# Moving a routed sum from GpSimd to VectorE, and w_o ahead of the zeros, in a transformer layer on one core

## The chip, the cores and the metric

One core of a Trainium2 chip runs the kernel. Its engines are TensorE (PE, with its weight loads as PEld), VectorE (DVE), ScalarE (ACT), GpSimd (POOL) and SyncE (SP), which issues most DMAs. The metric is the device time of one execution in microseconds, the median of several runs.

## The reference, cut to what matters

The layer adds causal attention and a mixture of experts, both computed from the layer-normed input, to the input. There are 1024 tokens of 256 values (two sequences of 512), 16 heads of 128, 60 experts of which each token takes 4, and a shared expert that every token takes.

```python
xn = layernorm(x)                                  # x: (2, 512, 256)
out = x + attention(xn) + ffn(xn)
# attention: q, k, v = xn @ w + b per head; softmax(q k^T / sqrt(128), causal) @ v; all heads @ w_o + b_o
# ffn:
shared = (silu(gate) * up) @ se_down.T * sigmoid(xn @ shared_gate_w.T)
weights, sel = top_k(softmax(xn @ gate_w.T), 4)
sparse = sum over the 4 chosen experts e of  weights[e] * ((silu(xn @ w1_e.T) * (xn @ w3_e.T)) @ w2_e.T)
ffn = shared + sparse
```

## The kernel before, in words

**Precision.** Every float32 matrix product is done as three passes over a high and a low part. So each operand is first copied (high) and then subtracted (low). These copies and subtractions are the `..._high`, `..._low` and `..._split` functions.

**Three phases.** The first phase normalizes the tokens, computes the shared expert in 6 column chunks for each of the two sequences, and routes: each (token, choice) pair gets a slot in a DRAM table `x_slots`, sorted by expert. The second phase is a loop of steps `u` = 0 to 32. Step `u` does softmax and weighing of attention unit `u` (a unit is one head of one sequence, 32 in all), projects unit `u + 1`, adds the output of unit `u - 1` and, in steps 1 to 23, passes four of the 91 expert tiles of 128 slots through their expert. Tiles read `x_slots` and write `y_slots`, both in DRAM. The third phase is the steps from `MIXED_END` = 24 on, where no expert tile is left: attention goes on, and the expert rows are gathered back from `y_slots` and summed into `acc`.

**Queues.** Every engine runs a program of its own, in order, and waits for the others by semaphores. The order in each program is written by hand.

**The first phase on SP.** SP issues the loads of x, the gates and the shared weights, the first attention weights, and then 16 DMAs that fill `x_slots` with zeros (L323, 91 x 128 rows of 1 KB), the two biases (L324, L325) and all of `w_o` in two loads of 1 MB each into `x_t` and `y_sb` (L327). It goes on to the expert weights of the first 8 tiles. VectorE needs all of `w_o` for `bias_heads` (L1211, L1214), which multiplies the rows of `w_o` by the value bias between the chunks 7 to 11 of the shared expert. GpSimd does the low parts of the shared expert (`seup_split`, `sedn_split`, `hidden_split`, interleaved by hand), waits for all zeros to land (L492), and then issues 32 indirect DMAs, which scatter the normed tokens into `x_slots` (L488). SP waits for all 32 (L347) and loads the first tokens into `x_t` (L349); ScalarE waits for them too before the first expert weights (L992). TensorE's first step reaches the transposes of the first tile (`turn_tokens`, L784) after it has done the projection of unit 1, the transposes of unit 0 and the scores of unit 1.

**The third phase.** On GpSimd, step 24 gathers four rows per token for token tile 0 (`fetch`, L514: one indirect DMA for each of the four choices, 128 rows of 1 KB). Then `combine` multiplies each gathered tile by its weight (L525) and adds it up in `moe` (L528), issuing each gather of the next token tile as soon as its buffer has been read. It does one token tile in each of the steps 24 to 31. GpSimd also still splits the last attention weights there (L437, L439). VectorE, in step `UNITS - 2` = 30, waits for all of it and adds the eight tiles of `moe` to `acc`:

```python
            def add_moe(u):
                dve.wait_ge(summed, (TOPK - 1) * TT)
                dve.wait_ge(a_acc, 2 * u)
                for t in range(TT):
                    dve.tensor_tensor(acc[:, t, :], acc[:, t, :], moe[:, t, :], ALU.add).then_inc(total, 1)
```

VectorE's order in such a step is: low parts of the query and key of unit `u + 1` (L1250), low parts of the transposed weights (L1275), four adds of the output of unit `u - 1` (L1304), the largest scores of unit `u + 1` (L1258, L1263), the low part of the values of unit `u + 2` (L1268), here `add_moe` in step 30, and then `attended(u)` (L1287, L1289), which takes the weighed values out of PSUM bank `G1`. TensorE's projection of the next step's key goes to that same bank and waits for it (`pe.wait_ge(a_ot, u - 1)`, L651), after the projection of the query (L649).

Of the kernel before, what the change touches and what calls it, by code (L numbers as in the profile page):

```python
# [18 lines left out]
ALU = mybir.AluOpType  # L19
# [3 lines left out]
P = 128  # L23
# [54 lines left out]
def due(count):  # L78

    return not isinstance(count, int) or count > 0  # L80
# [25 lines left out]
def layer_kernel(nc, x, w_qk, w_v, w_o, b_v, b_o, gates, se_up, se_down, w_up, w_down, out):  # L106
    with ExitStack() as ctx:
# [3 lines left out]
        def sem(name):  # L111
            return ctx.enter_context(nc.semaphore(name))
# [36 lines left out]
        def sb1(name, shape, dt=F32):  # L149
            return region.enter_context(nc.sbuf_tensor(name, shape, dt))  # L150
# [5 lines left out]
        region = ExitStack()  # L156
        moe = sb1("moe", [P, TT, D])
        got = sb1("got", [P, 4, D])
        part = sb1("part", [P, D])
        region.close()  # L160
# [71 lines left out]
        def value(ap):  # L232
# [39 lines left out]
                                    "uph", "up", "dnh", "dn"))  # L272
        scaled, summed = sem("scaled"), sem("summed")

# [4 lines left out]
        a_rs, a_out, a_acc, pad_rdy = sem("a_rs"), sem("a_out"), sem("a_acc"), sem("pad_rdy")  # L279
        total = sem("total")  # L280

# [3 lines left out]
        def _(sp):  # L285
# [30 lines left out]
            load_o(1, 0)  # L316

            sp.wait_ge(const0, 1)
            flat = x_slots.rearrange("(p r) d -> p r d", p=P)
            for k in range(ZERO_PARTS):  # L320
                rows = slice(k * TILES // ZERO_PARTS, (k + 1) * TILES // ZERO_PARTS)
                count = rows.stop - rows.start
                sp.dma_start(flat[:, rows, :], zeros[:, None, :].to_broadcast([P, count, D])).then_inc(zeroed, 16)  # L323
            sp.dma_start(bvT[:, :], b_v).then_inc(ld_bias, 16)  # L324
            sp.dma_start(bo_sb[:, :], b_o.to_broadcast([P, D])).then_inc(ld_bias, 16)  # L325
            for g, buffer in enumerate((x_t, y_sb)):
                sp.dma_start(buffer[:, :, :], w_o[g * RING:(g + 1) * RING].rearrange("h p n -> p h n")).then_inc(ld_wo_all[g], 16)  # L327

# [54 lines left out]
            for t in range(TT):  # L383
                if t < QT:
                    sp.wait_ge(total, t + 1)
                else:
                    sp.wait_ge(a_acc, 2 * UNITS - 1 + (t - QT) // 2)
                sp.dma_start(out[t * P:(t + 1) * P, :], acc[:, t, :]).then_inc(out_st, 16)
# [3 lines left out]
        def _(pool):  # L392
# [69 lines left out]

            seup_split(0)
            seup_split(1)
            seup_split(2)
            hidden_split(0)
            seup_split(3)
            hidden_split(1)
            seup_split(4)
            seup_split(5)  # L470
            hidden_split(2)
            sedn_split(0)
            hidden_split(3)
            sedn_split(1)
            hidden_split(4)
            sedn_split(2)
            sedn_split(3)
            hidden_split(5)
            split_values(0)
# [30 lines left out]
            def fetch(t, j):  # L510

                if due(t):
                    pool.wait_ge(scaled, TOPK * (t - 1) + j + 1)
                pool.indirect_dma_start(  # L514
                    out=got[:, j, :], out_offset=None, in_=y_slots[:, :],
                    in_offset=bass.IndirectOffsetOnAxis(ap=slot[:, j, t:t + 1], axis=0)).then_inc(fetched[j], 16)

            def combine(t, j):
                k = TOPK * t + j
                sums_before = (TOPK - 1) * t + max(j - 1, 0)  # L520
                pool.wait_ge(fetched[j], 16 * (t + 1))
                if due(sums_before):
                    pool.wait_ge(summed, sums_before)
                into = moe[:, t, :] if j == 0 else part[:, :]
                pool.tensor_scalar(into, got[:, j, :], top[:, t, j:j + 1], None, ALU.mult).then_inc(scaled, 1)  # L525
                if j:
                    pool.wait_ge(scaled, k + 1)
                    pool.tensor_tensor(moe[:, t, :], moe[:, t, :], part[:, :], ALU.add).then_inc(summed, 1)  # L528

            def step(u, j, n):  # L530
                s = 4 * j - 4
                if j == 2 and exists(n + 1, NH // 2):
                    split_values(n + 1)
                    split_query_key(n + 1, 0)
                if j == 3 and exists(n + 1, NH // 2):
                    split_query_key(n + 1, 1)
                if j == 0 and 0 < n < NH // 2:
                    split_output(n, 0)
                if j == 1 and n > 0:
                    split_output(n, 1)  # L540
                for m in range(PER_STEP):
                    up_low(n, s + m + 3)
                    down_low(n, s + m + 2)
                if isinstance(u, int) and u == MIXED_END:

                    pool.wait_ge(e_up, TILES)
                    for k in range(RING // 2):
                        pool.wait_ge(y_st[k], 16 * ((TILES - 1 - 2 * k) // RING + 1))
                    for j_ in range(TOPK):
                        fetch(0, j_)  # L550
                if isinstance(u, int) and MIXED_END <= u < MIXED_END + TT:
                    t = u - MIXED_END
                    for j_ in range(TOPK):
                        combine(t, j_)
                        if t + 1 < TT:
                            fetch(t + 1, j_)

# [314 lines left out]
        def _(act):  # L872
# [187 lines left out]

            seup_high(2)
            seup_high(3)
            act.wait_ge(rt_shift, 1)
# [4 lines left out]
            shared_silu(0)  # L1068
            seup_high(4)
            shared_high(0)  # L1070
            shared_silu(1)
            seup_high(5)
            shared_high(1)
            for k in range(2, 5):
                shared_silu(k)
                sedn_high(k - 2)
                shared_high(k)
            shared_silu(5)
            sedn_high(3)
            shared_high(5)  # L1080
            first_value_high()
# [18 lines left out]
        def _(dve):  # L1100
# [190 lines left out]
            def add_output(u, j, g):  # L1291
                if g == 0:
                    dve.wait_ge(a_rs, u + 1)
                    if due(u):
                        dve.wait_ge(a_acc, 2 * u)
                    else:
                        dve.wait_ge(bias_add, TT)
                    if isinstance(u, int) and u == UNITS - 2:
                        dve.wait_ge(total, TT)
                dve.wait_ge(a_out, 2 * u + 1 + g)  # L1300
# [7 lines left out]

            def add_moe(u):
                dve.wait_ge(summed, (TOPK - 1) * TT)  # L1310
                dve.wait_ge(a_acc, 2 * u)
                for t in range(TT):
                    dve.tensor_tensor(acc[:, t, :], acc[:, t, :], moe[:, t, :], ALU.add).then_inc(total, 1)  # L1313

# [29 lines left out]
            def step(u, j, n):  # L1344
# [30 lines left out]
                if exists(u + 2, UNITS):  # L1375
                    values_low(u + 2, 1 - j // 2, j % 2, G0)
                if isinstance(u, int) and u == UNITS - 2:
                    add_moe(u)
                hidden(n, s + 3)
# [103 lines left out]
```

## Time and profile before

| | |
|---|---|
| median of 3 runs | 689.45 us (686.23 to 689.74) |
| the profiled execution | 689.51 us, span of its instructions 687.8 us |
| TensorE busy | 630.5 us, 92% of the span |
| VectorE busy | 474.4 us, 69% |
| ScalarE busy | 416.7 us, 61% |
| GpSimd busy | 466.8 us, 68% |
| mean granted TensorE clock | 0.96 of full speed |

The shares are means over the three phases, and the phases have different limits. What a change in one of them is worth is read in that phase: which engine or transfer the last wait is for. Times in the rows below count from the start of the span.

### The profile page before, as it was taken

Reading aid. Unit: us, or ns where it says so; the run is one execution under the profiler, and the core shown is the slowest. Engines: PE = TensorE matmul, PEld = TensorE weight load, DVE = VectorE, ACT = ScalarE, POOL = GpSimd, SP = SyncE. Lnnn points to the kernel's source line nnn. Section 1 sums busy time; section 2 is a strip of 40 time slices with the busy share of each in tenths; the row PEclk is TensorE's granted clock in tenths of the full one; section 3 lists DMA queues with packets and bytes.
Section 4 is the critical chain, followed back from the end, with each engine's and each line's share of the span. In section 5 each row is a group of like instructions: output and inputs, shape, how many; then the busy total and the mean of one; then the engine's idle time right before and its main releaser. Section 6 shows DMA issues by size and latency. Waiting matters only on the chain.

```text
span 687.8 us, 14281 instructions
## 1 busy us (share of the span) xinstructions
PE 630.5 (92%) x4189; PEld 569.2 (83%) x4189; DVE 474.4 (69%) x1097; ACT 416.7 (61%) x1046; POOL 466.8 (68%) x428
## 2 busy tenths in 40 slices
PE   7978699999999999999999999999999999999805
PEld 4866488999999989999899998999999998778704
DVE  5665747777777767777777777777777766767514
ACT  3521237777778767777777777778777754343400
POOL 3583775676767666687667765786666727999970
PEclk8899799999999999999999999999999999999955
DMA  4999936556555665565565666555652122111111
GB/s 169 293 346 317 326 116 195 169 164 207 177 164 162 180 188 174 177 172 174 173 184 170 176 186 182 171 149 172 204 175 75 38 70 78 47 40 47 43 50 38
DMA packets 73539, 109.01 MB, mean 158 GB/s; under 512 B 6401, under 2 KB 48321, under 8 KB 73481
## 3 DMA queue, kind: packets, MB, share of 16 engines
q1 hardware_dynamic: 70409, 99.97, 47.0%
q0 software_dynamic: 3072, 8.39, 3.8%
q8 instruction: 21, 0.34, 0.2%
q14 instruction: 37, 0.30, 0.1%
HBM read 79.24 MB, written 29.10 MB: 158 GB/s over the span
## 4 chain that ended last, share of the span: by engine, by line
PE 67%; POOL 13%; SPq 8%; issue 5%; DVE 3%; DMA 2%; ACT 2%; POOLq 0%; ACTq 0%; DVEq 0%
PE bank L565 57%; POOL got L514 5%; SPq L323 5%; PE bank L698 3%; POOL part L525 3%; PE bank L773 3%; PE bank L784 3%; POOL moe L528 2%; DMA y_sb<-w_o 2%; SPq L295 2%; POOL moe L525 1%; PE bank L682 1%; DVE acc L1313 0%; POOL wqk_r L439 0%; ACT wup_r L994 0%
## 5 line engine op out<-in xcount | busy, mean ns | idle before, releaser
L500 POOL TENSOR_TENSOR wup_r<-wup,wup_r 128x704 fp32r<-128x704 f32 x91 | 154.7, 1700 | 102.4 <-ACT wup_r L994 102.4
L507 POOL TENSOR_TENSOR wdn_r<-wdn,wdn_r 88x512 fp32r<-88x512 f32 x91 | 117.5, 1292 | 33.3 <-ACT wdn_r L1002 33.1
L565 PE MATMUL bank<-xnT_r,wqk_r 128*128 128x512 f32 x384 | 101.7, 403 | 7.6 <-DVE v_r L1268 6.6
L565 PE MATMUL bank<-wup_r,xT_r 128*128 128x352 f32 x546 | 106.1, 329 | 0.0
L939 ACT ACTIVATE prob<-bank,nmaxs 128x128 f32<-128x128 f32 (+3 forms) x128 | 67.1, 528 | 52.5 <-DVE nmaxs L1263 52.5
L565 PEld LDWEIGHTS bank<-wup_r,xT_r 128*128 128x128 f32 x546 | 88.0, 189 | 2.2
L565 PEld LDWEIGHTS bank<-xnT_r,wqk_r 128*128 128x128 f32 x384 | 69.0, 188 | 22.1 <-issue 8.4
L565 PE MATMUL bank<-wdn_r,hT_r 88*128 88x256 f32 x546 | 81.9, 286 | 0.0
L565 PE MATMUL bank<-kT_r,qT_r 128*128 128x256 f32 (+2 forms) x384 | 78.8, 333 | 1.2 <-DVE probT_r L1275 1.2
L565 PE MATMUL bank<-wo_r,oT_r 128*128 128x256 f32 x384 | 58.1, 293 | 20.2 <-DVE oT_r L1289 20.2
L565 PEld LDWEIGHTS bank<-wdn_r,hT_r 88*128 88x128 f32 x546 | 74.6, 190 | 2.1
L565 PE MATMUL bank<-probT_r,v_r 128*128 128x256 f32 (+2 forms) x384 | 73.0, 330 | 1.1 <-DVE acc L1304 1.1
L994 ACT ACTIVATE wup_r<-wup 128x704 fp32r<-128x704 f32 x91 | 72.5, 799 | 0.0
L565 PEld LDWEIGHTS bank<-wo_r,oT_r 128*128 128x128 f32 x384 | 53.1, 199 | 20.8 <-DVE oT_r L1289 20.8
L1258 DVE TENSOR_REDUCE nmax<-bank 128x1 f32<-128x128 f32 (+3 forms) x128 | 57.9, 482 | 13.2 <-PE bank L682 13.1
L565 PEld LDWEIGHTS bank<-probT_r,v_r 128*128 128x128 f32 x384 | 61.3, 193 | 5.8 <-issue 1.3
L1275 DVE TENSOR_TENSOR probT_r<-bank,probT_r 128x512 fp32r<-128x512 f32 (+1 forms) x96 | 53.6, 592 | 14.1 <-ACT probT_r L958 14.1
L1013 ACT ACTIVATE y_sb<-bank 128x256 f32<-128x256 f32 x91 | 35.0, 384 | 41.6 <-PE bank L565 40.9
L565 PEld LDWEIGHTS bank<-kT_r,qT_r 128*128 128x128 f32 x384 | 57.3, 190 | 2.7 <-issue 1.4
L1002 ACT ACTIVATE wdn_r<-wdn 88x512 fp32r<-88x512 f32 x91 | 56.6, 622 | 0.0
L1304 DVE SCALAR_TENSOR_TENSOR acc<-bank,rsum,acc 128x256 f32<-128x256 f32 x128 | 52.9, 474 | 2.7 <-PE bank L565 2.7
L565 PE MATMUL bank<-wv_r,xnT_r 128*128 128x256 f32 x384 | 53.2, 287 | 0.5 <-POOL wv_r L439 0.5
(149 smaller groups left out, 1218.7 us busy)
## 6 DMA issues: line engine op xcount, KB each, us to landing
wup<-w_up SPq DMA_DIRECT2D x91, 352.0 KB, 3.6
wdn<-w_down SPq DMA_DIRECT2D x91, 176.0 KB
x_t<-x_slots SPq DMA_DIRECT2D x45, 256.0 KB, 2.8
y_slots<-y_sb SPq DMA_DIRECT2D x45, 256.0 KB, 2.5
x_slots<-zeros SPq DMA_DIRECT2D x11, 768.0 KB, 8.5
wqk_in<-w_qk SPq DMA_DIRECT2D x16, 257.0 KB, 3.3
x_slots<-zeros SPq DMA_DIRECT2D x5, 640.0 KB, 8.0
wv_in<-w_v SPq DMA_DIRECT2D x8, 256.0 KB, 3.7
```

The source lines that it names most:

```text
L323: sp.dma_start(flat[:, rows, :], zeros[:, None, :].to_broadcast([P, count, D])).then_inc(zeroed, 16)
L500: pool.tensor_tensor(wup_r[:, LO, s % SPLITS, :], wup[:, s % RING, :], value(wup_r[:, HI, s % SPLITS, :]), ALU.subtract).then_inc(e_up, 1)
L507: pool.tensor_tensor(wdn_r[:, LO, s % SPLITS, :], wdn[:, s % RING, :], value(wdn_r[:, HI, s % SPLITS, :]), ALU.subtract).then_inc(e_dn, 1)
L514: pool.indirect_dma_start(out=got[:, j, :], out_offset=None, in_=y_slots[:, :], in_offset=bass.IndirectOffsetOnAxis(ap=slot[:, j, t:t + 1] ...
L565: ins = pe.matmul(out_, stationary(a), moving(b), start=first and m == 0, stop=last and m == 2)
L939: ins = act.activation(prob[:, P_AT[q]:P_AT[q] + keys], banks[S_BANKS[bank]][:, at:at + keys], ACT.Exp, bias=nmaxs[:, b, q:q + 1], scale=S ...
L994: act.activation(wup_r[:, HI, s % SPLITS, :], wup[:, s % RING, :], ACT.Copy).then_inc(e_uph, 1)
L1002: act.activation(wdn_r[:, HI, s % SPLITS, :], wdn[:, s % RING, :], ACT.Copy).then_inc(e_dnh, 1)
L1013: act.activation(y_sb[:, k, :], banks[Y_BANK][:, (s % 2) * D:(s % 2 + 1) * D], ACT.Copy).then_inc(e_yc, 1)
L1258: ins = dve.tensor_reduce(nmax[:, b, q:q + 1], banks[S_BANKS[bank]][:, at:at + (q + 1) * P], AX.X, ALU.max, negate=True)
L1275: dve.tensor_tensor(probT_r[:, LO, to:to + cols], banks[bank][:, 0:cols], value(probT_r[:, HI, to:to + cols]), ALU.subtract).then_inc(a_pt, 1)
L1304: ins = dve.scalar_tensor_tensor(out=to, in0=banks[(G0, G1)[g]][:, m * D:(m + 1) * D], scalar=rsum[:, j % 2, q:q + 1], in1=to, op0=ALU.mul ...
```

## The change: what it does

Three things are changed. VectorE multiplies each gathered tile by its weight and adds it to `acc` in one instruction, four for one token tile in each of the steps 24 to 31, between the low part of the values and `attended`; GpSimd only gathers, and waits for VectorE (`combined`) before it gathers into a buffer again; `moe`, `part`, `add_moe` and the semaphores `scaled`, `summed` and `total` are gone. SP issues the biases and `w_o` ahead of the zeros. GpSimd does all splits of the shared expert's weights ahead of the splits of its hidden values, and ScalarE's high parts are put in an order that serves this.

```diff
-        moe = sb1("moe", [P, TT, D])
-        got = sb1("got", [P, 4, D])
-        part = sb1("part", [P, D])
+        got = sb1("got", [P, TOPK, D])
...
+            sp.dma_start(bvT[:, :], b_v).then_inc(ld_bias, 16)
+            sp.dma_start(bo_sb[:, :], b_o.to_broadcast([P, D])).then_inc(ld_bias, 16)
+            for g, buffer in enumerate((x_t, y_sb)):
+                sp.dma_start(buffer[:, :, :], w_o[g * RING:(g + 1) * RING].rearrange("h p n -> p h n")).then_inc(ld_wo_all[g], 16)
             sp.wait_ge(const0, 1)
             flat = x_slots.rearrange("(p r) d -> p r d", p=P)
             for k in range(ZERO_PARTS):
...
-            sp.dma_start(bvT[:, :], b_v).then_inc(ld_bias, 16)
-            sp.dma_start(bo_sb[:, :], b_o.to_broadcast([P, D])).then_inc(ld_bias, 16)
-            for g, buffer in enumerate((x_t, y_sb)):
-                sp.dma_start(buffer[:, :, :], w_o[g * RING:(g + 1) * RING].rearrange("h p n -> p h n")).then_inc(ld_wo_all[g], 16)
...
             for t in range(TT):
-                if t < QT:
-                    sp.wait_ge(total, t + 1)
-                else:
-                    sp.wait_ge(a_acc, 2 * UNITS - 1 + (t - QT) // 2)
+                sp.wait_ge(combined, TOPK * (t + 1))
+                sp.wait_ge(a_acc, 2 * (UNITS - 2) if t < QT else 2 * UNITS - 1 + (t - QT) // 2)
                 sp.dma_start(out[t * P:(t + 1) * P, :], acc[:, t, :]).then_inc(out_st, 16)
...
-            seup_split(0)
-            seup_split(1)
-            seup_split(2)
-            hidden_split(0)
-            seup_split(3)
-            hidden_split(1)
...
-            sedn_split(3)
-            hidden_split(5)
+            for c in range(CHUNKS):
+                seup_split(c)
+            for k in range(4):
+                sedn_split(k)
+            for c in range(CHUNKS):
+                hidden_split(c)
...
             def fetch(t, j):
                 if due(t):
-                    pool.wait_ge(scaled, TOPK * (t - 1) + j + 1)
+                    pool.wait_ge(combined, TOPK * (t - 1) + j + 1)
...
-            def combine(t, j):
-                k = TOPK * t + j
-                sums_before = (TOPK - 1) * t + max(j - 1, 0)
-                pool.wait_ge(fetched[j], 16 * (t + 1))
-                if due(sums_before):
-                    pool.wait_ge(summed, sums_before)
-                into = moe[:, t, :] if j == 0 else part[:, :]
-                pool.tensor_scalar(into, got[:, j, :], top[:, t, j:j + 1], None, ALU.mult).then_inc(scaled, 1)
-                if j:
-                    pool.wait_ge(scaled, k + 1)
-                    pool.tensor_tensor(moe[:, t, :], moe[:, t, :], part[:, :], ALU.add).then_inc(summed, 1)
...
-                if isinstance(u, int) and MIXED_END <= u < MIXED_END + TT:
-                    t = u - MIXED_END
+                if isinstance(u, int) and MIXED_END <= u < MIXED_END + TT - 1:
                     for j_ in range(TOPK):
-                        combine(t, j_)
-                        if t + 1 < TT:
-                            fetch(t + 1, j_)
+                        fetch(u - MIXED_END + 1, j_)
...
-                    if isinstance(u, int) and u == UNITS - 2:
-                        dve.wait_ge(total, TT)
+                    if isinstance(u, int) and u >= MIXED_END:
+                        dve.wait_ge(combined, TOPK * (u - MIXED_END + 1))
...
-            def add_moe(u):
-                dve.wait_ge(summed, (TOPK - 1) * TT)
-                dve.wait_ge(a_acc, 2 * u)
-                for t in range(TT):
-                    dve.tensor_tensor(acc[:, t, :], acc[:, t, :], moe[:, t, :], ALU.add).then_inc(total, 1)
+            def combine(u, t):
+                dve.wait_ge(a_acc, 2 * u)
+                for j in range(TOPK):
+                    if j:
+                        dve.wait_ge(combined, TOPK * t + j)
+                    dve.wait_ge(fetched[j], 16 * (t + 1))
+                    dve.scalar_tensor_tensor(out=acc[:, t, :], in0=got[:, j, :], scalar=top[:, t, j:j + 1], in1=acc[:, t, :],
+                                             op0=ALU.mult, op1=ALU.add).then_inc(combined, 1)
...
-                if isinstance(u, int) and u == UNITS - 2:
-                    add_moe(u)
+                if isinstance(u, int) and MIXED_END <= u < MIXED_END + TT:
+                    combine(u, u - MIXED_END)
                 hidden(n, s + 3)
                 if now:
                     attended(u)
```

ScalarE's order in the first phase becomes: the high parts of all chunks of the shared gate and up weights, the two exponentials of the routing, and then the silu and high part of the hidden chunks 0 and 1 with the four high parts of the shared down weights between them.

## Rows read from the trace of the kernel before

**Rows 1.** The page: the chain of work that ended last, by engine.
```profile
PE 67%; POOL 13%; SPq 8%; issue 5%; DVE 3%; DMA 2%; ACT 2%; POOLq 0%; ACTq 0%; DVEq 0%
```

**Rows 2.** Waits from 566 us on: who waited for whom, total us, times, longest.
```profile
DVE acc L1313 <- POOL moe L528: 18.2, 1, 18.2
```

**Rows 3.** Timeline of VectorE, steps 25, 30 and 31: start us, us, instruction.
```profile
590.02 0.69 DVE L1268 TENSOR_TENSOR v_r<-bank,v_r 128x512 fp32r<-128x512 f32 x1 [1.53 <-ACT v_r L949]
590.63 0.68 DVE L1287 CAST oT_r<-bank 128x512 fp32r<-128x512 f32 x1
591.34 0.69 DVE L1289 TENSOR_TENSOR oT_r<-bank,oT_r 128x512 fp32r<-128x512 f32 x1
...
649.40 0.17 DVE L1263 TENSOR_SCALAR nmaxs<-nmax 128x4 f32<-128x4 f32 x1
667.76 2.77 DVE L1313 TENSOR_TENSOR acc<-acc,moe 128x256 f32<-128x256 f32 x8 [18.20 <-POOL moe L528]
670.45 0.68 DVE L1287 CAST oT_r<-bank 128x512 fp32r<-128x512 f32 x1
```

**Rows 4.** Timeline of TensorE, steps 26, 30 and 31.
```profile
590.86 3.05 PE L565 MATMUL bank<-xnT_r,wqk_r 128*128 128x512 f32 x12 [0.85 <-DVE v_r L1268]
...
647.92 2.17 PE L565 MATMUL bank<-probT_r,v_r 128*128 128x512 f32 x12
...
671.91 2.93 PE L565 MATMUL bank<-wo_r,oT_r 128*128 128x256 f32 x12 [18.74 <-DVE oT_r L1289]
675.90 3.86 PE L565 MATMUL bank<-probT_r,v_r 128*128 128x512 f32 x12 [1.06 <-DVE acc L1304]
```

**Rows 5.** Groups of instructions, 560 to 690 us: busy us, mean ns, idle before.
```profile
L514 POOL DMA_INDIRECT got<-y_slots,slot x32 | 32.5, 1015 | 15.6 <-issue 10.8 <-POOL moe L528 2.4 <-POOL moe L525 1.9
...
L1263 DVE TENSOR_SCALAR nmaxs<-nmax 128x4 f32<-128x4 f32 x8 | 3.6, 446 | 0.3
```

**Rows 6.** Timeline of VectorE, first phase: the bias sum over the heads.
```profile
71.50 0.35 DVE L1211 TENSOR_SCALAR bias_part<-x_t,bvT 128x256 f32<-128x256 f32 x1 [9.91 <-DMA y_sb<-w_o]
...
77.69 2.04 DVE L1214 SCALAR_TENSOR_TENSOR bias_part<-y_sb,bvT,bias_part 128x256 f32<-128x256 f32 x4
```

**Rows 7.** DMA issues: size of each, median us from issue to landing.
```profile
x_t<-x_slots SPq DMA_DIRECT2D x45, 256.0 KB, 2.8
...
got<-y_slots,slot POOLq DMA_INDIRECT x32, 2.8
```

**Rows 8.** Timeline of SP's queue, first phase: zeros, and the first token loads.
```profile
20.46 32.68 SPq L323 DMA_DIRECT2D x_slots<-zeros  x16
...
105.95 1.93 SPq L349 DMA_DIRECT2D x_t<-x_slots  x4
```

**Rows 9.** The tile x_slots, on GpSimd: duration ns min/median/max, first and last start.
```profile
L488 POOL DMA_INDIRECT x_slots<-xn,slot x32: 965/969/1341, 60.7 to 102.5; - x32
```

**Rows 10.** Timeline of GpSimd, first phase: the second scatter.
```profile
62.25 0.97 POOL L488 DMA_INDIRECT x_slots<-xn,slot  x1 [0.30 <-issue]
```

**Rows 11.** Timeline of TensorE: the shared expert resuming, and the first tile's transposes.
```profile
74.67 8.43 PE L565 MATMUL bank<-xnT_r,seup_r 128*118 128x512 f32 x24 [8.30 <-DVE s_hid_sb L1232]
...
110.48 0.39 PE L784 MATMUL bank<-ident,x_t 128*128 128x128 f32 x2
```

**Rows 12.** Stretches: busy us of PE, PEld, DVE, ACT, POOL; clock, DMA share, GB/s.
```profile
54.00:57.00 3.00, 3.00 (x20) 2.58 (x19) 2.90 (x8) 0.33 (x1) 0.00 (x0) 1.00 1.04 344
69.00:72.00 3.00, 0.00 (x0) 0.00 (x0) 0.46 (x2) 0.00 (x0) 2.39 (x3) 0.70 1.04 353
80.00:81.00 1.00, 1.00 (x5) 0.77 (x4) 1.00 (x3) 0.04 (x1) 1.00 (x1) 0.79 0.95 342
99.00:108.00 9.00, 6.48 (x42) 5.47 (x40) 6.29 (x16) 3.95 (x8) 3.52 (x4) 1.00 0.30 93
615.00:627.00 12.00, 11.27 (x73) 9.84 (x73) 8.53 (x19) 5.00 (x15) 10.82 (x14) 1.00 0.16 44
652.00:656.00 4.00, 1.17 (x10) 0.93 (x9) 0.00 (x0) 1.36 (x3) 3.69 (x5) 0.73 0.11 33
```

More of the change, by code:

```diff
@@ L272, in layer_kernel @@
                                     "uph", "up", "dnh", "dn"))
-        scaled, summed = sem("scaled"), sem("summed")
+        combined = sem("combined")
         a_q, a_k, a_v, a_qh, a_kh, a_vh, a_qs, a_ks, a_vs = (
@@ L279, in layer_kernel @@
         a_rs, a_out, a_acc, pad_rdy = sem("a_rs"), sem("a_out"), sem("a_acc"), sem("pad_rdy")
-        total = sem("total")
         block = ctx.enter_context(nc.Block())
@@ L461, in split_output @@
                 split(wo_in[:, h, :], wo_r[:, h, HI, :], wo_r[:, h, LO, :], 5 * n + 3 + h, split_o[h])
-            seup_split(0)
-            seup_split(1)
-            seup_split(2)
-            hidden_split(0)
-            seup_split(3)
-            hidden_split(1)
[L469 to L476, printed above, removed]
-            sedn_split(3)
-            hidden_split(5)
+            for c in range(CHUNKS):
[4 more added lines that the diff above has]
+                hidden_split(c)
             split_values(0)
@@ L1059, in step @@
                 tokens_high(n, s + 5)
-            seup_high(2)
-            seup_high(3)
+            for c in range(2, CHUNKS):
+                seup_high(c)
             act.wait_ge(rt_shift, 1)
@@ L1068, in _ @@
             shared_silu(0)
-            seup_high(4)
+            sedn_high(0)
             shared_high(0)
+            sedn_high(1)
             shared_silu(1)
-            seup_high(5)
+            sedn_high(2)
             shared_high(1)
-            for k in range(2, 5):
+            sedn_high(3)
+            for k in range(2, CHUNKS):
                 shared_silu(k)
-                sedn_high(k - 2)
                 shared_high(k)
-            shared_silu(5)
-            sedn_high(3)
-            shared_high(5)
             first_value_high()
```

## The prediction, made before the change was run

> **What bounds the kernel now.** I read the page first, then the chain of waits, then the timelines of the stretches where the chain leaves TensorE. The chain by engine gives TensorE 67%, GpSimd 13% and SP's queue 8% [rows 1]. The middle, steps 1 to 23, is TensorE's and the change does not touch it. GpSimd's share lies in the last phase and SP's at the front, and these two places the change edits.
>
> In the last phase the steps run at their own pace until step 30; there VectorE waits 18.2 us, once, for GpSimd's sum [rows 2]. It is free at 649.40 + 0.17 = 649.6 us and goes on with `attended(30)` only at 670.45 [rows 3]. TensorE's weighing, which `attended(30)` needs, ended at 647.92 + 2.17 = 650.1 [rows 4]. So GpSimd costs 670.45 - 650.1 = 20.4 us, and it costs them once; the seven steps ahead of it hide the rest.
>
> At the front two chains run side by side and meet at the first tile's transposes at 110.48 [rows 11]. One is the shared expert: VectorE idles 9.9 us for `w_o` before the bias sum [rows 6], and TensorE idles 8.3 us behind VectorE [rows 11]. The other is zeros, 32 scatters, token load: the zeros have landed when the first scatter starts at 60.7, and the last of the 32 starts at 102.5 [rows 9]; SP sees all landed at 105.95 [rows 8]; the token load takes about 2.8 [rows 7], which makes 108.75. The second chain is only 110.48 - 108.75 = 1.7 us behind the first. The reader is to see that the front has two nearly equal paths, and that shortening one alone gains nothing past the other.
>
> **The last phase, part by part.** Removed: the wait and the eight adds in step 30, 20.4 us as above.
>
> Added: four instructions of VectorE in each of the steps 24 to 31. The nearest row is the bias sum, the same kind of instruction in the same shape, from SBUF, each waiting for the one before: 4 take 2.04 us [rows 6]. Where they stand decides their price. In step 25 the low part of the values starts at 590.02, `attended` at 590.63 and its second half at 591.34 for 0.69, so bank G1 is free at 592.03 [rows 3]. TensorE starts the query at 590.86; query and key are 12 matmuls in 3.05 us, so the key would start at about 590.86 + 1.5 = 592.4 [rows 4]. It has 0.35 us to spare. With 2.04 us in front, G1 is free at 594.1, and the key is 2.04 - 0.35 = 1.7 us late. The key's low part, the transposed weights, the output adds and the scores stand behind it, and the step's circle closes through VectorE, so each step is 1.7 us longer. This holds for steps 24 to 29, after which there is no projection left: 6 x 1.7 = 10.2 us. In step 30 the combine takes 649.6 to 651.6 against 650.1, 1.5 us. In step 31 it lies beside the last weighing (2.17 us at the full clock, [rows 4]) and costs nothing; without that cover it would be 2.0. Bounds for all of this: 0, if the circle has slack that I do not see, and 8 x 2.04 = 16.3.
>
> Given back: a 128x4 operation (L1263) takes 0.17 us in step 30 but 0.45 in the mean of 8 [rows 3, 5] while GpSimd multiplies and adds. All eight stand on the circle: 8 x (0.446 - 0.170) = 2.2 us, if GpSimd's work was the cause; bounds 0 and 2.2, and I take 2.2, as little but gathers is left there.
>
> The gathers: one takes GpSimd 1.0 us and lands in 2.8 [rows 5, 7]. With 0.3 between them, as between the scatters [rows 10], four are issued in 5.2 us and are in by 8 us after the first buffer is read, within a step of 12 to 14 us. GpSimd's splits come behind them and are needed later in the step. I cost this at nothing; without that cover each step would wait for the excess.
>
> The clock: after the 18.7 us gap the last two outputs and the last weighing run at half clock: 3.86 us for the weighing against 2.17, and 2.93 for an output, which in that ratio would be 1.65 [rows 4]. All at full clock would give back 1.7 for the weighing, 1.2 for the last output and about 0.6 for the one before, which VectorE's adds overlap: 3.5 us. But the clock fell within 652 to 656 us (mean 0.73, [rows 12]), soon after TensorE's last work, and this end has more gaps than now. Between 0 and 3.5 I take half, 1.8.
>
> Sum: -20.4 + 10.2 + 1.5 - 2.2 - 1.8 = -12.7 us.
>
> **The front, part by part.** Moved ahead of the zeros: two loads of 1 MB, a bias tile of 128 KB and one of 8 KB, 2.23 MB and four issues on SP's queue. Behind them wait 16 zero DMAs, for them GpSimd's 32 scatters, and for these SP's token loads and ScalarE's first expert weights. While the zeros are written the DMA engines are full (share 1.04 at 344 GB/s, [rows 12]); 2.23 MB at 344 GB/s are 6.5 us. Bounds: 0, if loads and zero writes do not hold each other up, and 11, the time from the zeros' landing at 60.7 to the end of VectorE's wait for `w_o` at 71.5 [rows 6, 9], in which scatters ran too. I take 6.5.
>
> The Trainium skill (DMA: Bandwidth & Descriptors, section "Queues, rings and completion order") has each DMA engine consume the descriptors of one issuing queue in ring order. No row here shows whether a write would pass a load, but by that rule it does not, and the delay would be the bytes' own time, the 6.5 taken.
>
> The scatters: 965 ns at the least and 1,341 at most [rows 9]. With the bias sum done earlier some of the slow ones may become fast; from 60.7 to 102.5 they take 41.8 us for 31 intervals, and at 0.97 + 0.30 us [rows 10] it would be 39.4. Of these 2.4 us I take 1.0; bounds 0 and 2.4.
>
> The shared expert gets its `w_o` some 10 us earlier. That brings TensorE to the first tile at about 100 instead of 110.48, where it then waits for the tokens. So the gain is lost but for the 1.7 us by which the zeros' chain was behind. The order of the splits is in the same chain, so I cost it at nothing too: it is hidden behind the scatters.
>
> The wait has a price of its own. When TensorE idled 8.3 us from about 66.4, the clock fell (mean 0.70 in 69 to 72), and after resuming at 74.67 it came back at about 80.4 (mean 0.79 in 80 to 81) [rows 11, 12]. 5.7 us at half clock do 2.9 us of full work. Now it idles some 14 us before the tokens, so the same falls on the first tile's work: 2.9, bounds 0 and 2.9.
>
> Sum: +6.5 - 1.7 - 1.0 + 2.9 = +6.7 us. Bounds: -1.7 (zeros not delayed) and 11 - 1.7 + 2.9 = +12.2.
>
> **Together.** -12.7 + 6.7 = -6.0 us. The profiled execution took 689.51 us with a span of 687.8; the median of the runs is 689.45, so the sum holds for both: 683.5 us.
>
> **The rivals.** *A, the zeros are not delayed.* For it: the trace has no load queued ahead of zeros. Against: the engines are full [rows 12]. The front then gives -1.7, in all -14.4: 675.1.
>
> *B, the zeros are delayed by the full 11 us and no scatter gets faster.* For it: that is what `w_o` took behind them; against, scatters shared those 11 us. +12.2 - 12.7 = -0.5: 689.0, no change.
>
> *C, the combine costs no step time.* For it: VectorE idles 1.53 us in each step before the values [rows 3]; against, the instructions stand behind that gap, not in it. -22.9 + 6.7 = -16.2: 673.3.
>
> *D, slower: the clock falls in steps 24 to 30.* TensorE would have 0.85 + 1.7 = 2.5 us of idle time in each, with the query's projection between the two parts [rows 4]. One stretch speaks against it: 99 to 108 us, with 6.48 of 9 us busy, stayed at 1.00 [rows 12]; the last steps have some 11.3 us of busy time in 12 [rows 12], and 11.3 in 13.7 would still be above that. If it fell, the matmuls of a step, at least 10 of these 11.3 us, would take 20, against 13.7: 6 us more in six steps, +36 on the forecast, 720 us. It decides as soon as one step in two falls. The Trainium skill (TensorE: Matmul & The Clock Gate, section "HAM oscillation — how this bites in real kernels") tells of matmul loops that fall back to the low clock at each wait; that is this rival, and the stretch above did not do so.
>
> **How the numbers follow.** About 0.5% (3.4 us, 686.0) is what a measurement of this kernel can tell from no change. My forecast has 0.60, of it 0.55 under 686.0 and 0.05 within the bound; A 0.13; C 0.08; B 0.13, of it 0.09 within and 0.04 slower; D 0.03; 0.03 stays for other things within the bound. Faster: 0.55 + 0.13 + 0.08 = 0.76; same 0.05 + 0.09 + 0.03 = 0.17; slower 0.04 + 0.03 = 0.07. The range goes from 674.5, which takes in A, to 689, which takes in most of B. The forecast's own range is 679 to 687.5.
>
> **What the profile after would show.** Right: VectorE never waits 18 us in step 30; combines of about 0.5 us an instruction between L1268 and L1287's places; TensorE idle 1.7 us in the middle of each projection of steps 25 to 30, which last 13.7 us; the first scatter at 67 instead of 60.7; the bias sum without a wait near 61; TensorE idle 10 to 14 us before the first tile, which comes at about 114, then half clock. Wrong: a first scatter at 61 or at 71 (A, B), steps of 12 us (C), a granted clock under 1 in the last steps (D), or a combine that waits for a gather.

## The result, and the profile after

The kernel after takes 683.88 us (median of 9 runs, 682.7 to 686.17), the kernel before beside it 689.32 (9 runs, 686.23 to 690.31): ratio 0.9931, 95% interval 0.9913 to 0.9950, or 5.4 us. The profiled execution took 683.72 us with a span of 682.0, 5.8 us less than the one before. The last phase gained 12.65 us of it (from the start of step 24's query projection to the end, 121.5 before, 108.85 after), and up to that projection 6.85 were lost (566.30 to 573.15). These two figures belong to one pair of executions; the experiments below put both halves lower.

The chain of waits, by engine, answers to [rows 1]: GpSimd falls from 13% to 5%, VectorE rises from 3% to 10%.

```profile
PE 65%; DVE 10%; SPq 8%; issue 5%; POOL 5%; ACT 3%; DMA 2%; ACTq 0%; DVEq 0%
```

Waits from 566 us on, against [rows 2]: the 18.2 us are gone. GpSimd now waits 49 us for VectorE's sums, which costs nothing, as the gathers still land in time; TensorE waits 1.6 to 1.7 us, once a step, for the attended values.

```profile
POOL got L500 <- DVE acc L1285: 49.1, 14, 7.7
...
PE bank L536 <- DVE oT_r L1258: 11.6, 8, 1.7
```

VectorE in step 25, and in steps 30 and 31, against [rows 3]: the four multiply-adds (L1285) stand between the values and the attended copies.

```profile
598.30 0.69 DVE L1237 TENSOR_TENSOR v_r<-bank,v_r 128x512 fp32r<-128x512 f32 x1 [1.53 <-ACT v_r L920]
598.90 2.04 DVE L1285 SCALAR_TENSOR_TENSOR acc<-got,top,acc 128x256 f32<-128x256 f32 x4
600.86 0.68 DVE L1256 CAST oT_r<-bank 128x512 fp32r<-128x512 f32 x1
601.58 0.69 DVE L1258 TENSOR_TENSOR oT_r<-bank,oT_r 128x512 fp32r<-128x512 f32 x1
...
665.35 0.17 DVE L1232 TENSOR_SCALAR nmaxs<-nmax 128x4 f32<-128x4 f32 x1
665.43 2.05 DVE L1285 SCALAR_TENSOR_TENSOR acc<-got,top,acc 128x256 f32<-128x256 f32 x4
667.39 0.69 DVE L1256 CAST oT_r<-bank 128x512 fp32r<-128x512 f32 x1
...
672.48 2.05 DVE L1285 SCALAR_TENSOR_TENSOR acc<-got,top,acc 128x256 f32<-128x256 f32 x4
```

TensorE, against [rows 4]: the projection is cut in two by the wait. Its query half starts every 13.75 us (585.38, 599.13 and so on). In this execution both last weighings are at the full clock.

```profile
585.38 1.64 PE L536 MATMUL bank<-xnT_r,wqk_r 128*128 128x512 f32 x6 [0.61 <-DVE v_r L1237]
...
599.13 1.63 PE L536 MATMUL bank<-xnT_r,wqk_r 128*128 128x512 f32 x6 [0.61 <-DVE v_r L1237]
602.42 1.64 PE L536 MATMUL bank<-xnT_r,wqk_r 128*128 128x512 f32 x6 [1.66 <-DVE oT_r L1258]
...
663.87 2.18 PE L536 MATMUL bank<-probT_r,v_r 128*128 128x512 f32 x12
...
672.59 2.18 PE L536 MATMUL bank<-probT_r,v_r 128*128 128x512 f32 x12 [2.03 <-DVE acc L1273]
```

The group that answers to L1263 of [rows 5], the small VectorE instruction ahead of the softmax: 171 ns for 446.

```profile
L1232 DVE TENSOR_SCALAR nmaxs<-nmax 128x4 f32<-128x4 f32 x8 | 1.4, 171 | 0.3
```

The front. The bias sum starts without a wait, at 60.76 for 71.50 [rows 6]. SP issues the zeros from 26.90 for 20.46 [rows 8]; they have landed when the first scatter starts, at 69.02 for 60.7 [rows 9]. TensorE then stands idle for 15 us before the first tile, at 115.11 for 110.48 [rows 11]. Here are SP's queue, GpSimd and TensorE. The row of 13.25 us is the issue of the second load of the shared down weights, which has to wait behind the first.

```profile
4.18 13.25 SPq L292 DMA_DIRECT2D sedn_in<-se_down  x1
...
22.44 4.42 SPq L318 DMA_DIRECT2D y_sb<-w_o  x1
26.90 33.55 SPq L324 DMA_DIRECT2D x_slots<-zeros  x16
```

```profile
69.02 1.60 POOL L474 DMA_INDIRECT x_slots<-xn,slot  x1 [20.33 <-DMA x_slots<-zeros]
```

```profile
115.11 0.69 PE L755 MATMUL bank<-ident,x_t 128*128 128x128 f32 x2 [15.22 <-DMA x_t<-x_slots]
115.44 2.91 PE L536 MATMUL bank<-wv_r,xnT_r 128*128 128x256 f32 x12
```

Stretches, with the columns of [rows 12] (the last three are granted clock, DMA share and GB/s): the shared down weights' load, w_o's loads, the zeros, the work behind the first tile, and two steps of the last phase.

```profile
9.00:18.00 9.00, 8.10 (x56) 6.76 (x56) 7.44 (x19) 6.44 (x13) 4.20 (x4) 1.00 0.15 53
...
21.00:30.00 9.00, 4.90 (x21) 3.58 (x20) 3.31 (x10) 3.41 (x7) 2.73 (x3) 0.98 1.03 266
35.00:60.00 25.00, 22.93 (x165) 19.77 (x164) 18.63 (x38) 6.84 (x13) 9.81 (x11) 0.93 1.04 351
...
115.00:118.00 3.00, 2.89 (x14) 2.90 (x15) 0.42 (x1) 1.19 (x5) 2.59 (x2) 0.50 0.95 291
...
640.00:653.00 13.00, 10.96 (x70) 9.44 (x71) 9.72 (x22) 4.51 (x13) 5.08 (x6) 1.00 0.15 42
653.00:667.00 14.00, 10.79 (x66) 8.74 (x64) 11.53 (x26) 5.50 (x17) 4.74 (x5) 1.00 0.25 76
```

The stretch with w_o's loads moves 266 GB/s at a share of 1.03, the zeros 351 at 1.04: full engines do not mean one rate. The 266 are not w_o's alone, as other weights are still arriving: the kernel before, with no w_o ahead, moves 253, 233 and 246 GB/s in the three microseconds from 21 to 24, with the engines full too.

### The profile page after: what moved, and what is told of

It reads as the page before. It is cut to its first block, busy times and chain, and to the rows that moved or that the text cites. A ratio compares the mean times of both kernels' runs of the same rounds, so it can differ in the third digit from the quotient of the medians.

```text
span 682.0 us, 14265 instructions
## 1 busy us (share of the span) xinstructions
PE 623.2 (91%) x4189; PEld 561.1 (82%) x4189; DVE 479.4 (70%) x1121; ACT 416.7 (61%) x1046; POOL 415.1 (61%) x372
## 4 chain that ended last, share of the span: by engine, by line
PE 65%; DVE 10%; SPq 8%; issue 5%; POOL 5%; ACT 3%; DMA 2%; ACTq 0%; DVEq 0%
PE bank L536 55%; POOL x_slots L474 5%; SPq L324 4%; PE bank L669 3%; PE bank L744 3%; PE bank L755 3%; DVE acc L1273 2%; SPq L292 2%; DVE probT_r L1244 2%; DVE nmax L1227 2%; DMA x_slots<-zeros 2%; DVE acc L1285 1%; ACT prob L910 1%; PE bank L653 1%; DVE oT_r L1258 1%
## 5 line engine op out<-in xcount | busy, mean ns | idle before, releaser
L536 PE MATMUL bank<-xnT_r,wqk_r 128*128 128x512 f32 x384 | 103.1, 404 | 16.1 <-DVE oT_r L1258 10.1
L536 PE MATMUL bank<-probT_r,v_r 128*128 128x256 f32 (+2 forms) x384 | 71.5, 325 | 2.0 <-DVE acc L1273 2.0
L500 POOL DMA_INDIRECT got<-y_slots,slot x32 | 31.4, 980 | 63.9 <-DVE acc L1285 49.1
L536 PE MATMUL bank<-wo_r,oT_r 128*128 128x256 f32 x384 | 55.7, 285 | 1.5 <-DVE oT_r L1258 1.5
```

The source lines that it names most:

```text
L500: pool.indirect_dma_start(out=got[:, j, :], out_offset=None, in_=y_slots[:, :], in_offset=bass.IndirectOffsetOnAxis(ap=slot[:, j, t:t + 1] ...
L536: ins = pe.matmul(out_, stationary(a), moving(b), start=first and m == 0, stop=last and m == 2)
```

## The experiments

Theory: the last phase gains some 12.7 us and the front gives back about half, by two separate mechanisms. Rival: one of them is nothing, and the 5.4 us are the other alone.

**Each half alone.** The first kernel has the new sum with the old front; the second has the new front with the old sum.

```diff
 # e1: from the kernel after
-            (bvT, bo_sb, w_o loads ahead of the zeros)
+            (behind them, and the splits in the old order)
 # e2: from the kernel before
+            (bvT, bo_sb, w_o loads ahead of the zeros, splits first; GpSimd's combine kept)
```

> The sum on VectorE alone: w_o goes back behind the zeros and the splits of the shared expert back into their old order; the last phase stays as changed. Theory (the last phase gave 12.7 us and the front took 6.9 of it back): 689.3 - 12.7 = 676.6 us, the first scatter at 60.7 us, the first tile's transposes at 110.5, and from the last expert tile to the end the same 109 us as in the changed kernel. Rival (the front's changes cost nothing, and the last phase gave only 5.5): 683.9 us.

> The two front changes alone: w_o ahead of the zeros and the shared splits first, with GpSimd's sum and VectorE's eight adds as before. Theory: the first scatter at 69 us, TensorE idle for about 15 us before the first tile, 689.3 + 6 to 7 = 695.5 to 696.5 us. Rival 1 (the front's changes cost nothing): 689.3 us. Rival 2 (w_o some 10 us earlier is a gain of its own): 679 to 683 us.

Measured: 678.12 us, ratio 0.9844 (0.9821 to 0.9867), and 694.19, ratio 1.0082 (1.0058 to 1.0105). By their medians against 688.78 for the kernel before measured beside them, -10.7 and +5.4 add up to -5.3. The front is a loss on its own, and no part of it is needed by the sum. Both halves are smaller than the theory had them (676.6, and 695.5 to 696.5). In the profiled execution of the first kernel, its slowest, the first tile comes at 113.61 and not at 110.5: there SP is held for 15.63 us behind the load of the shared down weights, where it is 13.29 in the kernel before.

**Which part of the front.** The kernel after, with w_o and the biases behind the zeros; the splits stay first.

```diff
-            (bvT, bo_sb, w_o loads ahead of the zeros)
+            (behind the zeros)
```

> The changed kernel with only w_o and the biases put back behind the zeros; the splits of the shared expert stay first. Theory (the front's loss is the bytes of w_o in the queue of the zeros, and the splits' order is worth nothing): as the kernel with the whole front undone, 676.6 us within 1 us. Rival (the order of the splits is what costs, through VectorE's routing work that waits for the hidden splits): 683.9 us, as the changed kernel.

Measured: 677.72 us (676.88 to 678.57), ratio 0.9845 (0.9822 to 0.9868), like the first kernel with the old splits. So the order of the splits is worth nothing that can be seen, and the front's price is w_o's place. Its first scatter starts at 60.88, and TensorE reaches the first tile without a wait:

```profile
110.21 0.39 PE L755 MATMUL bank<-ident,x_t 128*128 128x128 f32 x2
```

**Where the sum stands.** The kernel after, with each step's four multiply-adds behind the attended copies.

```diff
-                    combine(u, u - MIXED_END)
                 hidden(n, s + 3)
                 if now:
                     attended(u)
+                    combine(u, u - MIXED_END)
```

> The changed kernel with the four multiply-adds of a token tile moved behind the copies of the weighed values out of bank G1, in each step; the front stays as changed. Theory (the price is where they stand: they hold bank G1, for which TensorE's key projection waits; behind it VectorE had 1.28 us and then 0.6 us idle): steps 25 to 30 take 11.9 to 12.2 us instead of 13.75, TensorE's wait of 1.64 us in the middle of the projection is gone, but the last tile's sum then stands ahead of the last output adds (0.8 us): 683.9 - 11.3 + 0.8 = 673.4 us. Rival (VectorE's 2.04 us are on the step's circle wherever they stand): 683.9 us.

Measured: 675.17 us (674.12 to 675.61), ratio 0.9803 (0.9779 to 0.9826), 8.7 us under the changed kernel. From step 25 on, steps are 11.86 to 11.87 us but for two (12.26 and 12.23, one with a 0.93 us wait for a weight split that now comes behind the gathers), and the projection is one run of 12 matmuls again. The expected 673.4 was missed by 1.8: 0.7 of it lies in the two longer steps (72.29 us from the first to the seventh projection, where 80.99 - 5 x 1.88 would be 71.6), the rest at the end, where the last sum stands ahead of the last output adds and the last matmuls are at the low clock. Here are TensorE, then VectorE.

```profile
645.17 3.04 PE L536 MATMUL bank<-xnT_r,wqk_r 128*128 128x512 f32 x12 [0.58 <-DVE v_r L1237]
...
661.91 3.12 PE L536 MATMUL bank<-probT_r,v_r 128*128 128x512 f32 x12 [2.19 <-DVE acc L1273]
666.54 2.93 PE L536 MATMUL bank<-wo_r,oT_r 128*128 128x256 f32 x12 [1.51 <-DVE oT_r L1258]
```

```profile
666.40 2.04 DVE L1285 SCALAR_TENSOR_TENSOR acc<-got,top,acc 128x256 f32<-128x256 f32 x4
668.64 1.74 DVE L1273 SCALAR_TENSOR_TENSOR acc<-bank,rsum,acc 128x256 f32<-128x256 f32 x4 [0.20 <-DVE acc L1285]
```

**The sum placed by what it delays.** Behind the copies in steps 24 to 29, ahead of them in 30 and 31; w_o behind the zeros.

```diff
+                if UNITS - 2 <= u < UNITS:
                     combine(u, u - MIXED_END)
                 ...
                     attended(u)
+                if MIXED_END <= u < UNITS - 2:
+                    combine(u, u - MIXED_END)
```

> The changed kernel with w_o and the biases loaded behind the zeros again, and the sum of a token tile (four multiply-adds) issued behind the two copies of the attended values in steps 24 to 29, but ahead of them, as in the changed kernel, in steps 30 and 31. Theory: the sum costs what it holds up (1.88 us a step from 24 to 29, since the release of the bank that the next projection writes is queued behind it), and in steps 30 and 31 it lies beside TensorE's weighing when it stands ahead. Then the steps are 11.87 us again, six times 1.88 us less than with w_o behind alone (677.7): 666.4 us, or 667 with one late weight split of 0.7 us. Rival: what the placement behind the copies gives is bounded by the end, as with all sums behind (675.2 us), since VectorE's total work is the same: 674 to 676 us.

Measured: 667.53 us (666.84 to 668.85), ratio 0.9695 (0.9676 to 0.9713): 10.2 us under the kernel with w_o behind alone, as the step price says. The rival's figure was badly chosen: the 675.2 us it leans on have w_o ahead, and without those 6.2 us it would be 669.0. Against that the median decides weakly. The end is 2.1 us shorter than with all sums behind (25.94 us from the seventh projection on, where it was 28.03), but nearly all of this is the clock: the last weighing takes 2.17 us and the last output 1.70, where they took 3.12 and 2.93. Two later kernels with the same end have 3.52 and 1.69, and 2.60 and 2.93, so it is not shown that the place in steps 30 and 31 brings this.

**What holds the zeros.** SP sits 13 us behind the first load of the shared down weights, 118 partitions wide, while 0.15 of the transfer engines' time is used (9 to 18 us, above). The kernel after, with the sums placed as in the run before, and that load cut in two; w_o stays ahead.

```diff
-            sp.dma_start(sedn_in[:, 0:5, :], se_down[0:5 * CW, :]...)
+            down = se_down[0:5 * CW, :]...
+            sp.dma_start(sedn_in[0:112, 0:5, :], down[0:112])
+            sp.dma_start(sedn_in[112:CW, 0:5, :], down[112:CW])
```

> The changed kernel with w_o ahead as it is, the sums placed as in the run beside it, and the first load of the shared down weights cut into one of 112 partitions and one of 6. Theory: in the kernels so far that load holds the queue for 13.4 us while 0.16 of the transfer engines' time is used (9 to 18 us); the zeros are late by this and by the 2.23 MB of w_o and the biases, and the tokens follow them. With the hole closed the first scatter starts some 7.5 us earlier (61.5 us for 69.0), the first tile 107.6 us for 115.1, and the kernel takes 665.5 us, less than the run beside it though w_o is loaded ahead. Rival: the width of the load is not what leaves the engines idle there, and the zeros come at 69 us as before: then the front costs its 6 us and the time is 673 us.

Measured: 663.61 us (662.45 to 664.91), ratio 0.9634 (0.9614 to 0.9653). SP issues the zeros at 16.20 instead of 26.90, the first scatter starts at 58.40 instead of 69.02, and the first tile comes at 104.65, the last two some 3 us earlier than expected. No run has the placed sums with w_o ahead and the load whole; as 667.53 and the 6.2 us of w_o's place make 673.7, the cut is worth about 10 us (an estimate from these medians). Three views: SP, the stretch from 9 to 18 us, TensorE.

```profile
4.34 0.49 SPq L293 DMA_DIRECT2D sedn_in<-se_down  x1
...
16.20 33.51 SPq L326 DMA_DIRECT2D x_slots<-zeros  x16
```

```profile
9.00:18.00 9.00, 8.05 (x52) 7.44 (x53) 6.81 (x19) 6.06 (x12) 3.59 (x4) 0.81 1.09 293
```

```profile
104.65 0.69 PE L757 MATMUL bank<-ident,x_t 128*128 128x128 f32 x2 [8.74 <-DMA x_t<-x_slots]
```

The first load is the cause: cut into 112 and 6 partitions it takes SP 1 us, and the second, unchanged, is issued in 1.22 us. The Trainium skill (DMA: Bandwidth & Descriptors, section "Why a DMA increments its semaphore by 16 and not by 1") has a transfer use the largest number of engines, up to 16, that divides the slowest dimension of both its sides, here the partitions: 2 for 118 and 16 for 112. The share agrees: 0.15 of 16 engines are 2.4, against 1.09 with the load cut. That it is the width and not the cut as such rests on this share alone, as no run cuts the load elsewhere.

**GpSimd's arithmetic put back.** The kernel after, with four multiplies and four adds on GpSimd in each of steps 24 to 30, whose result nothing reads.

```diff
+                    for j_ in range(TOPK):
+                        pool.tensor_scalar(part[:, 0, :], bo_sb[:, :], top[:, 0, j_:j_ + 1], None, ALU.mult)
+                        pool.tensor_tensor(part[:, 1, :], bo_sb[:, :], part[:, 0, :], ALU.add)
```

> The changed kernel with work added: in each of the steps 24 to 30 GpSimd also does four multiplies and four adds of 128 x 256 that nothing reads (0.94 and 0.73 us each in the trace of the kernel before), behind its gathers. Theory: the small VectorE instruction ahead of the softmax (128 x 4, 0.17 us) was stretched to as much as 1.0 us in the kernel before by GpSimd's arithmetic, which is why the steps there were 11.90 to 12.70 us; it is stretched again where the two meet, and each step is longer by as much: between 0.3 and 0.9 us a step, the end 1 to 5 us later than the changed kernel's 683.9. Rival: the stretch came from elsewhere (VectorE's late schedule or the gathers themselves): that instruction stays at 0.17 us, steps stay at 13.75 us and the time at 683.9 us.

Measured: 693.23 us (691.89 to 693.9), ratio 1.0068 (1.0051 to 1.0084), 9.4 us over the changed kernel, more than either theory. The small instruction is stretched again, to 0.27 to 0.32 us where it meets the added work, which speaks for the theory; but that is at most 0.15 us a step, less than the least expected. Two things not foreseen made most of the loss. The weight splits queue behind the added work, and TensorE waits for them, 5.07 us here and 1.52 in the next step; the step with the longer wait takes 19.77 us for 13.76. And the end, from the seventh projection on, takes 31.07 us for 27.86: the sum itself is stretched there, from 2.05 to 2.38 and 2.97 us in steps 30 and 31, and the two last outputs take 2.74 and 1.99 us for 1.68 and 1.70. The sum takes 2.80 us in one step too, beside a weight split. VectorE, GpSimd and TensorE:

```profile
608.54 0.30 DVE L1240 TENSOR_SCALAR nmaxs<-nmax 128x4 f32<-128x4 f32 x1
...
630.19 2.80 DVE L1293 SCALAR_TENSOR_TENSOR acc<-got,top,acc 128x256 f32<-128x256 f32 x4
```

```profile
608.34 0.92 POOL L533 TENSOR_SCALAR part<-bo_sb,top 128x256 f32<-128x256 f32 x1
...
630.06 1.09 POOL L436 TENSOR_TENSOR wqk_r<-wqk_in,wqk_r 128x512 fp32r<-128x512 f32 x1
```

```profile
612.12 2.90 PE L544 MATMUL bank<-wv_r,xnT_r 128*128 128x256 f32 x12 [5.07 <-POOL wv_r L436]
```

The Trainium skill (SBUF — State Buffer, section "Who interferes with whom") says that a VectorE instruction with two inputs in SBUF contends with a GpSimd instruction that reads SBUF, that a `tensor_scalar` can contend too, and that an instruction with at most one such input, outside the modes that use both ports, does not. The trace agrees: over the phase the mean of the sum's instructions rises from 483 to 553 ns, that of the output adds, which read one input from a bank, stays at 470.

**TensorE kept busy.** The kernel after, with 64 matmuls that nothing reads where TensorE waits for the first tile.

```diff
+                if isinstance(u, int) and u == 0:
+                    for _ in range(64):
+                        pe.matmul(banks[H_BANK][:, :], identb[:, :], identb[:, None, :].to_broadcast([P, 4, P]), ...)
                 turns(n, s + 2)
```

> The changed kernel with 64 matmuls of 128 x 512 bf16 added that nothing reads, where TensorE waits 15 us for the first token tile (0.22 us each: 14 us). Theory: after this wait the granted clock is half for some 3 us, which costs 1.3 to 1.4 us (the offset of the steps behind it over that of the first tile); with TensorE busy to the end of the wait the clock stays at 1.00, the matmuls behind the first tile take 1.68 us for 2.91, and the kernel 682.5 us. Rival: the fall has nothing to do with the idle time ahead, or the work behind the first tile waits for something else just as long: 683.9 us, or a little more if the added matmuls reach past the arrival.

Measured: 681.52 us (680.75 to 682.61), ratio 0.9892 (0.9870 to 0.9914), 2.4 us under the changed kernel, 1 us more than the theory gives, which is within the spread of the executions (682.7 to 686.17 there, 680.75 to 682.61 here). The work behind the first tile takes 1.68 us for 2.91, and the granted clock is 1.00 from 99 to 140 us.

```profile
98.69 13.98 PE L797 MATMUL bank<-identb 128*128 128x512 bf16 x64
114.52 0.44 PE L755 MATMUL bank<-ident,x_t 128*128 128x128 f32 x2 [1.85 <-DMA x_t<-x_slots]
114.71 1.68 PE L536 MATMUL bank<-wv_r,xnT_r 128*128 128x256 f32 x12
```

**The best version.** The split load and the placed sums, with w_o behind the zeros.

```diff
 # e6 with
-            (bvT, bo_sb, w_o loads ahead of the zeros)
+            (behind the zeros)
```

> The last version with w_o and the biases behind the zeros again: both cuts of the front together. Theory: what w_o ahead costs is the transfer time it takes from the zeros, whatever stands before them. The zeros land 6 to 8 us earlier than with w_o ahead (51 us for 58.4), the last scatter starts at 93, the first tile comes at 98 us for 104.65, so TensorE, which is there at 96, hardly waits and the half clock behind the wait goes as well (1 to 2 us): 655 to 657 us. Rival: with the hole closed w_o ahead is hidden, since the slots of the tokens are only ready at 52 to 53 us and the bias sum then holds TensorE up: 662 to 664 us.

Measured: 656.22 us (654.2 to 657.28), ratio 0.9511 (0.9489 to 0.9533), the fastest of all. The first scatter starts at 51.14, and TensorE comes to the first tile at 100.09 without a wait. w_o ahead still costs 7.4 us with the hole closed.

## Why the prediction came out as it did

The forecast was 683.5 and the median 683.88. The two mechanisms hold, but so close a total is in part luck: several terms missed, in opposite directions, and both halves were put too large. By the medians the new sum gives 10.7 us with the old front (688.78 to 678.12) and 10.3 with the new one (694.19 to 683.88), not 12.7; the front costs 5.4 with the old sum and 5.8 to 6.2 with the new one (678.12 and 677.72 to 683.88), not 6.7. The figures against 683.88 compare kernels whose neighbours, runs of the kernel before, differ by 0.5 us. What the pair of profiles shows above that (12.65 and 6.85) is the spread between executions. The term that failed in the last phase is the end's clock; at the front they are the zeros' delay and the half clock.

The last phase was put at -12.7 and came out at -12.65 in the pair of profiles.
- The wait and the adds, -20.4: gone.
- The sum's price, 6 x 1.7: the step is 13.75 us instead of 11.87, so 6 x 1.88 = 11.3. The mechanism was right: G1's release is late, and everything behind it with it. The spare time of 0.35 us left out what passes between the release and the next matmul, 0.15 us here (601.58 + 0.69 = 602.27, and the key's matmuls start at 602.42). The kernel with the sums behind the copies shows that this price depends on the place.
- L1263's stalls, -2.2: the instruction is at 171 ns in all eight steps, and the first and the seventh projection start 80.99 us apart, less 5 x 1.88 for the sum 71.6, where it was 73.77, so 2.2 less. That GpSimd's sum stretches it is shown: with the old sum kept under the new front it takes 0.22 to 1.00 us in five steps again, with the new sum under the old front 0.17 in all. The multiplies and adds are only a part of it (0.10 to 0.15 us where they were put back). In the kernel before, the longest ended within 0.02 us of the end of a weight split, and the two next (0.55 and 0.66 us) within 0.03 of the end of a gather's issue; in the kernel after GpSimd stands idle whenever this instruction runs. VectorE and GpSimd before:

```profile
600.19 1.00 DVE L1263 TENSOR_SCALAR nmaxs<-nmax 128x4 f32<-128x4 f32 x1
...
637.05 0.66 DVE L1263 TENSOR_SCALAR nmaxs<-nmax 128x4 f32<-128x4 f32 x1
```

```profile
599.88 1.29 POOL L439 TENSOR_TENSOR wqk_r<-wqk_in,wqk_r 128x512 fp32r<-128x512 f32 x1
...
636.72 1.02 POOL L514 DMA_INDIRECT got<-y_slots,slot  x1
```

- Step 30, +1.5: the attended copies start 1.3 us behind the weighing (667.39 against 663.87 + 2.18).
- The end's clock, -1.8: from the step-30 copies to the end of the span 17.35 us became 14.61, 2.7 less. This is the step that failed: the runs do not show that the change gives the clock back. The kernel with the old sum and the new front waits 19.32 us at the same place and has its last weighing at the full clock all the same, 2.17 us for 3.86:

```profile
679.44 2.93 PE L555 MATMUL bank<-wo_r,oT_r 128*128 128x256 f32 x12 [19.32 <-DVE oT_r L1277]
683.43 2.17 PE L555 MATMUL bank<-probT_r,v_r 128*128 128x512 f32 x12 [1.06 <-DVE acc L1292]
```

On the other hand, four kernels end with the changed kernel's instructions, itself among them: in three the last weighing takes 2.17 or 2.18 us, in the one with TensorE kept busy 3.63. The mean granted clock of the changed kernel was 0.985 in the profiled execution and 0.977 to 0.980 in the eight others. What decides the clock at the end stays open; without this term the forecast for the last phase is -10.9, near what the medians show.

The front was put at +6.7 and came out at +6.85 in the pair of profiles.
- The zeros, +6.5: 8.3 measured. SP's issue came 6.44 later, but the landing 1.9 more. The failed step is the rate. 2.23 MB were divided by the 344 GB/s at which the zeros are written; the stretch of the loads moved at 266 with the engines as full, and 2.23 / 266 makes 8.4 us. That fits, but no run isolates the rate: with the hole closed the same bytes put the first scatter 7.3 us later (58.40 for 51.14).
- The slack, -1.7, and the scatters, -1.0: 1.6 less from token load to tile, 1.1 less over the scatters, and 1.0 less from the last scatter to the load. The first tile is 4.6 later, where 3.8 were summed.
- The half clock after the wait, +2.9: the clock was half for some 3 us, not 5.7, and the offset of the work grew by 1.35. The 5.7 were read from another wait, with other work behind it. Yet in the kernel with the split load it is half to about 109, over 4 us, after a shorter wait (8.7 us): its length is not fixed by the wait's. After the 5.07 us wait in the kernel with GpSimd's arithmetic put back it is half for some 3 us as well (0.51 from 612 to 615 us).
- The splits, 0: shown.
- Not foreseen: the loop takes 0.9 us longer. From the first tile to step 24's projection five kernels without that wait, the one before among them, need 455.8 to 457.1 us, and the five with it 456.8 to 458.0; the means differ by 1.4, the price of the clock, and what is left is the spread between executions.

Of the rivals, A falls by the first scatter at 69.02, not 61. That time lies as far from the forecast's 67 as from B's 71; B falls by the front's price, 5.4 to 6.85 us and not 12.2. D falls by the clock, 1.00 in every stretch from 570 to 681 us. C falls for the change as made, but it is what placing the sum behind the copies brings.

## What to carry to other kernels

Work moved to a less loaded engine costs what its place holds up there, not its duration: put it behind the instruction whose release others wait for. Whether the last steps, where no projection follows, want it ahead is not settled here. A transfer moved ahead is paid by everything behind it in the queue, at its own rate; look first for a hole in the queue, such as a share of 0.15 under a load of 118 partitions. Two errors that cancel make a good total and a bad guide, so check the terms against the trace, and a term as small as the spread between executions against more than one pair of profiles.

## What the runs showed that was not expected

One load of 590 KB over 118 partitions held SP's queue for some 13 us in most executions, and for 14.73 and 15.63 in two; cut to 112 and 6 it took 1, and the zeros landed 10.6 us earlier. With the transfer engines full in both cases, a stretch of weight loads moved 266 GB/s and zero writes 351. VectorE's sum, with two inputs in SBUF, was 0.76 us longer beside one weight split of GpSimd. After waits of 18.7 and 19.3 us at the same place, TensorE's clock stayed at half to the end in one execution (0.50 from 656 to 684 us) and was full again behind the first output in another (1.00 from 683 to 687).
